# Sixteen products on zeros ahead of the first transposes, in place of ten

## The chip, the cores and the metric

The kernel runs on all 8 NeuronCores of one Trainium2 chip, each core on its own sequence. The metric is the device time of the slowest core, in microseconds (us). TensorE (PE) does matrix products and transposes, VectorE is DVE, ScalarE is ACT, GpSimd is POOL, and SyncE (SP) issues most of the transfers.

## The reference

For each of 8 sequences `x` of 512 rows and 128 columns, in float32:

```
x = x + 0.5 * ffn(layernorm(x))
x = x + attn(layernorm(x))
x = x + 0.5 * ffn(layernorm(x))

ffn(x):  h = silu(x @ w1.T * s1) * (x @ w2.T * s2)      # 128 -> 512, ternary weights
         h = gelu(h @ h1.T * t1); h = gelu(h @ h2.T * t2)   # 512 -> 512
         return h @ w3.T * s3                            # 512 -> 128
attn(x): 16 causal heads of width 8 with rotary positions, output product,
         residual, then a gated network of width 512 with residual
```

## The kernel before

Each core holds its sequence as four tiles of 128 rows and works on them as two halves, `j` = 0 and 1, of 256 rows. One program text per engine is written out by hand, in order, and the engines meet at semaphores. Nothing is scheduled by a planner: the order on TensorE is the order of the lines of its block.

The part that the change touches is the very beginning. SyncE asks for the input (`x<-in_x`) as its first transfer, then the two gated weights `raw_w1` and `raw_w2`, then the hidden weights. VectorE clears a PSUM bank, writes the small constants `zero16` and `ones`, and signals `dve_consts`; then it waits for the input, takes mean and variance of each half (L153, L157, L163), lets POOL raise the variance to the power -0.5 (L183), and writes the normalised rows `xn` (L192). TensorE waits for `dve_consts`, runs `pe_keep_clock(pe, "start")`, waits for the identity matrix that POOL makes, and transposes the first half of `xn` in two instructions (L250, `f1.pe_xT`). ScalarE copies the result out of PSUM (L287). Two more products on zeros (`"xT f"`) fill the time of that copy. Then come the products with the gated weights (L310), the gates on ScalarE and VectorE (L334, L340, L357, L380), and the hidden layer's products (L413), of which the first waits for the last low half that POOL computes at L380.

A product on zeros is one bf16 matmul that reads a single column of zeros, spread to a 128x128 weight and to 128x512 data, and writes PSUM bank 7. The code is

```python
def pe_keep_clock(pe, where, bank=CTX_BANK):
    zeros = zero16[:, 0:1]
    for _ in range(KEEP_CLOCK[where]):
        pe.matmul(psum[:, bank, :], zeros.to_broadcast([P, P]), zeros.to_broadcast([P, S]), start=True, stop=True)
```

and TensorE's block opens with

```python
pe.wait_ge(dve_consts, 1)
pe_keep_clock(pe, "start")
pe.wait_ge(ident_ready, 1)
f1.pe_xT(pe, "a", 0, ident[:, :])
pe_keep_clock(pe, "xT f")
```

Of the kernel before, what the change touches and what calls it, by code (L numbers as in the profile page):

```python
# [515 lines left out]
def score_units():  # L516
# [6 lines left out]
UNITS = score_units()  # L523
NU = len(UNITS)

KEEP_CLOCK = {"start": 10, "xT f": 2, "hT 0": 2, "qkv 1": 3, "hT 1": 2, "qkv 3": 5, "max": 6,
              "cT 0": 1, "wo 0": 2, "wo": 3, "xT ia": 4, "xT a": 4}
XT_AFTER = 1
Y_AFTER = 2
# [20 lines left out]
def build(nc, x_in, ffn_w12, ffn_h, ffn_w3, ffn_scales, ffn_s3, attn_qkvo, attn_w13, attn_w2, attn_norms,  # L550
          tables, out):
    with ExitStack() as ctx:
# [169 lines left out]
# [5 lines that stand above are left out]
# [706 lines left out]
```

## Time and profile before

| What | Value |
|---|---|
| Median of 3 timed runs | 147.82 us (147.79 to 148.28) |
| Time of the profiled execution | 148.45 us |
| Its span, slowest core (7), first to last instruction | 146.9 us |
| Spans of the other seven cores | 144.5 to 145.4 us |
| TensorE busy on core 7 | 130.7 us, 89% |
| ScalarE, VectorE, GpSimd busy on core 7 | 88.7, 81.5, 36.1 us |
| Share of TensorE in the chain that ended last | 77% |
| Products on zeros (L726) on core 7 | 44, busy 13.1 us |

### The profile page before, as it was taken

How to read it: one execution, taken by the hardware profiler on the slowest of the kernel's cores; microseconds unless marked ns; L12 is line 12 of the kernel's file. 1: busy time of each engine (PE TensorE's matmuls, PEld its weight loads, DVE VectorE, ACT ScalarE, POOL GpSimd, SP SyncE). 2: the span in 40 equal slices, each digit the busy share in tenths (PEclk: the TensorE clock that was granted, in tenths of full speed). 3: DMA queues.
4: the chain of work that ended last, by engine and by line, in shares of the span. 5: the costliest groups of instructions: out<-in, count | busy, mean ns of one | idle time of the engine just before them, and what ended most of it. 6: DMA issues, size and time to landing. Idle time of an engine off the chain costs nothing.

```text
span 146.9 us, 3238 instructions; the slowest of 8 cores (144.5 to 146.9 us)
## 1 busy us (share of the span) xinstructions
PE 130.7 (89%) x920; PEld 98.7 (67%) x920; DVE 81.5 (55%) x207; ACT 88.7 (60%) x196; POOL 36.1 (25%) x66
## 2 busy tenths in 40 slices
PE   4689979999888789999999999697699987999992
PEld 1168679999744465667557564445399755999992
DVE  1527986564488469989948911023564766553011
ACT  4025898851466599488738759673352258997520
POOL 6243760000445900013305124231300123300000
PEclk9968999999999999999999999999999999999999
DMA  1958003420200000000000000000000000000002
GB/s 55 262 199 265 9 4 93 146 86 8 68 0 2 0 4 2 0 0 0 4 2 0 0 4 0 0 4 0 0 2 4 0 0 7 0 4 4 4 0 71
DMA packets 2612, 4.84 MB, mean 33 GB/s; under 512 B 672, under 2 KB 1056, under 8 KB 2592
## 3 DMA queue, kind: packets, MB, share of 16 engines
q1 hardware_dynamic: 2448, 4.56, 10.0%
q8 instruction: 13, 0.21, 0.5%
q14 instruction: 7, 0.06, 0.1%
q10 hardware_dynamic: 144, 0.01, 0.1%
HBM read 4.30 MB, written 0.26 MB: 31 GB/s over the span
## 4 chain that ended last, share of the span: by engine, by line
PE 77%; issue 6%; ACT 6%; DVE 5%; DMA 2%; POOL 2%; DVEq 0%; ACTq 0%; POOLq 0%
PE psum L413 21%; PE psum L894 9%; PE psum L447 8%; PE psum L854 7%; PE psum L928 6%; PE psum L301 4%; PE psum L310 4%; PE psum L827 4%; DMA x<-in_x 2%; PE psum L856 2%; ACT wide L839 2%; PE psum L770 2%; PE psum L250 2%; PE psum L726 1%; PE psum L326 1%
## 5 line engine op out<-in xcount | busy, mean ns | idle before, releaser
L413 PE MATMUL psum<-wide,h 128*128 128x256 f32 x256 | 31.7, 284 | 1.5 <-POOL wide L380 1.1
L413 PEld LDWEIGHTS psum<-wide,h 128*128 128x128 f32 x256 | 30.9, 192 | 2.1 <-issue 2.1
L863 DVE TENSOR_REDUCE neg_max<-psum 128x1 f32<-128x384 f32 (+3 forms) x44 | 25.7, 637 | 4.5 <-PE psum L856 3.9
L905 ACT ACTIVATE place<-psum 128x512 f32<-128x512 f32 x40 | 22.3, 619 | 9.5 <-PE psum L894 9.2
L916 POOL TENSOR_SCALAR_AFFINE_SELECT place<-place 128x512 f32<-128x512 f32 x16 | 10.0, 635 | 35.3 <-ACT place L905 35.3
L854 PE MATMUL psum<-wide,qT 128*128 128x512 f32 (+1 forms) x44 | 18.0, 427 | 0.7 <-ACT qT L833 0.4
L894 PE MATMUL psum<-qT,wide 128*128 128x384 f32 (+2 forms) x64 | 17.9, 356 | 0.3
L726 PE MATMUL psum<-zero 128*128 128x512 bf16 x44 | 13.1, 423 | 2.0 <-DVE ones L1158 2.0
L183 POOL TENSOR_TENSOR ln_factor<-ln_base,exponent 128x2 f32<-128x2 f32 x8 | 5.6, 694 | 32.8 <-DVE ln_base L163 32.5
L437 ACT ACTIVATE hy<-psum,scales 128x256 f32<-128x256 f32 x16 | 7.6, 477 | 9.1 <-PE psum L413 8.9
L894 PEld LDWEIGHTS psum<-qT,wide 128*128 128x128 f32 x64 | 10.3, 192 | 3.1 <-issue 2.8
L856 PE MATMUL psum<-mask,ident 128*128 128x128 bf16 (+2 forms) x44 | 11.2, 254 | 0.0
L928 PE MATMUL psum<-place,V 128*16 128x256 f32 (+3 forms) x144 | 9.8, 404 | 1.1 <-ACT ctxs L945 1.1
L455 DVE TENSOR_TENSOR x<-x,psum 128x256 f32<-128x256 f32 x6 | 2.5, 421 | 14.4 <-PE psum L447 14.4
L334 ACT ACTIVATE place<-psum,scales 128x256 f32<-128x256 f32 x16 | 7.5, 469 | 4.9 <-PE psum L310 3.3
L357 DVE SCALAR_TENSOR_TENSOR place<-psum,scales,place 128x256 f32<-128x256 f32 x16 | 7.5, 481 | 5.2 <-PE psum L310 2.3
L854 PEld LDWEIGHTS psum<-wide,qT 128*128 128x128 f32 x44 | 8.3, 189 | 2.8 <-issue 2.5
L430 DVE TENSOR_TENSOR wide<-place,wide 128x256 fp32r<-128x256 f32 x16 | 6.8, 425 | 5.9 <-ACT place L424 5.9
L839 ACT ACTIVATE wide<-psum,tables 128x512 fp32r<-128x512 f32 x14 | 8.6, 715 | 1.7 <-PE psum L827 1.7
L380 POOL TENSOR_TENSOR wide<-place,wide 128x256 fp32r<-128x256 f32 x10 | 7.2, 731 | 9.2 <-ACT wide L340 9.2
L310 PE MATMUL psum<-place,raw_w 128*128 128x256 f32 x32 | 9.1, 439 | 0.2 <-ACT place L287 0.2
L726 PEld LDWEIGHTS psum<-zero 128*128 128x128 bf16 x44 | 4.6, 107 | 6.5 <-issue 4.6
(112 smaller groups left out, 208.0 us busy)
## 6 DMA issues: line engine op xcount, KB each, us to landing
raw_h<-in_ffn_h SPq DMA_DIRECT2D x4, 512.0 KB, 4.8
raw_w<-in_ffn_w SPq DMA_DIRECT2D x2, 256.0 KB, 4.2
place<-in_attn_w SPq DMA_DIRECT2D x2, 256.0 KB, 3.8
x<-in_x SPq DMA_DIRECT2D x1, 256.0 KB, 3.7
w<-in_ffn_w SPq DMA_DIRECT2D x1, 256.0 KB, 3.4
wa<-in_attn_qkvo SPq DMA_DIRECT2D x1, 256.0 KB, 3.4
iw<-in_attn_w SPq DMA_DIRECT2D x1, 256.0 KB, 2.8
out_x<-x SPq DMA_DIRECT2D x2, 128.0 KB, 1.8
```

The costliest lines, as they stand in the source:

```text
L310: pe.matmul(bank, w[:, c * P:(c + 1) * P], self.b.xTw[:, j], start=True, stop=True).then_inc(self.ring.filled, 1)
L413: last = pe.matmul(bank, w[:, k, cols], self.b.H[:, j, src, k, dp], start=(k == 0 and dp == HI), stop=(k == KC - 1 and dp == LO))
L447: last = pe.matmul(bank[:, i * P:(i + 1) * P], self.b.hy[:, j, k, i * P:(i + 1) * P], w[:, k, :], start=(k == 0 and i == 0), stop=(k == KC ...
L726: pe.matmul(psum[:, bank, :], zeros.to_broadcast([P, P]), zeros.to_broadcast([P, S]), start=True, stop=True)
L839: last = act.activation(kz[:, HG * c + r], M.bank(("kT", c)), ACT.Copy, scale=rows[:, r:r + 1])
L854: pe.matmul(heads, qT[:, c, i * P:(i + 1) * P], kz[:, HG * c + r0:HG * c + r0 + n, 0:width], start=True, stop=False)
L856: pe.matmul(heads[:, :, i * P:width], ident16[:, :], mask16[:, :].unsqueeze(1).to_broadcast([P, n, P]), start=False, stop=True).then_inc(X ...
L863: v.tensor_reduce(neg_max[:, c % 2, i, r0:r0 + n], seen, AX_X, ALU.max, negate=True).then_inc(X.read["dve"], 1)
L894: last = pe.matmul(bank[:, col:col + S - j * P if j != 3 else S], kz[:, HG * c + r, j * P:(j + 1) * P], qT[:, c, j * P:S], start=True, sto ...
L905: act.activation(PT[:, c % 2, u], psum[:, score_bank(n), :], ACT.Exp, scale=SCALE).then_inc(exps, 1)
L916: g.affine_select(out=view, in_=view, compare_op=ALU.is_ge, fill=0.0, base=0, pattern=[[0, HG], [1, P]], channel_multiplier=-1).then_inc(m ...
L928: last = pe.matmul(psum[SLOT * r:SLOT * r + NV, bank, first:past], V[:, j, HG * c + r, :], PT[:, c % 2, u, at + first:at + past], start=(j ...
```

## The change

The table `KEEP_CLOCK` gives the number of products on zeros at each place. One entry changes, that for the place ahead of the first transposes. No wait, buffer, transfer or other instruction changes.

```diff
-KEEP_CLOCK = {"start": 10, "xT f": 2, "hT 0": 2, "qkv 1": 3, "hT 1": 2, "qkv 3": 5, "max": 6,
+KEEP_CLOCK = {"start": 16, "xT f": 2, "hT 0": 2, "qkv 1": 3, "hT 1": 2, "qkv 3": 5, "max": 6,
               "cT 0": 1, "wo 0": 2, "wo": 3, "xT ia": 4, "xT a": 4}
```

## Rows read from the trace of the kernel before

**Rows 1.** Spans and mean granted clock of each core.

```profile
core 2: 144.5 us, clock 1.000
...
core 5: 144.8 us, clock 0.999
core 6: 145.4 us, clock 1.000
core 7: 146.9 us, clock 0.988
```

**Rows 2.** Chain that ended last, core 7: start, duration, what.

```profile
1.07 3.66 DMA x<-in_x
...
6.90 0.61 DVE xn L192 x2
...
7.65 0.42 PE psum L250 x2
```

**Rows 3.** Timeline of TensorE, core 7: start, duration, instruction, idle time before it.

```profile
1.95 3.94 PE L726 MATMUL psum<-zero 128*128 128x512 bf16 x10 [1.95 <-DVE ones L1158]
...
7.65 0.41 PE L250 MATMUL psum<-ident,xn 128*128 128x128 f32 x2 [1.76 <-DVE xn L192]
...
8.69 2.05 PE L310 MATMUL psum<-place,raw_w 128*128 128x256 f32 x4 [0.19 <-ACT place L287]
...
19.23 4.09 PE L413 MATMUL psum<-wide,h 128*128 128x256 f32 x32 [1.14 <-POOL wide L380]
```

**Rows 4.** Busy time in stretches of 1 us, core 7; PEclk is the granted clock.

```profile
8.00:9.00 1.00, 0.81 (x4) 0.34 (x2) 0.51 (x2) 0.39 (x1) 0.00 (x0) 0.84 0.80 307
9.00:10.00 1.00, 1.00 (x3) 0.82 (x3) 0.00 (x0) 0.02 (x1) 0.16 (x1) 0.50 0.41 168
...
12.00:13.00 1.00, 1.00 (x6) 0.90 (x5) 0.24 (x1) 0.78 (x2) 0.00 (x0) 0.95 0.76 201
```

**Rows 5.** Timeline of TensorE, core 6, the same columns as rows 3.

```profile
1.95 4.43 PE L726 MATMUL psum<-zero 128*128 128x512 bf16 x10 [1.95 <-DVE ones L1158]
7.72 0.41 PE L250 MATMUL psum<-ident,xn 128*128 128x128 f32 x2 [1.34 <-DVE xn L192]
...
8.76 1.10 PE L310 MATMUL psum<-place,raw_w 128*128 128x256 f32 x4 [0.19 <-ACT place L287]
...
17.63 1.09 PE L413 MATMUL psum<-wide,h 128*128 128x256 f32 x7 [1.14 <-POOL wide L380]
```

**Rows 6.** Weight loads of TensorE, core 6: the third and the tenth.

```profile
2.33 0.15 PEld L726 LDWEIGHTS psum<-zero 128*128 128x128 bf16 x1 [0.28 <-issue]
...
5.32 0.15 PEld L726 LDWEIGHTS psum<-zero 128*128 128x128 bf16 x1 [0.28 <-issue]
```

**Rows 7.** Weight load of TensorE, core 7: the tenth.

```profile
5.30 0.10 PEld L726 LDWEIGHTS psum<-zero 128*128 128x128 bf16 x1 [0.26 <-issue]
```

**Rows 8.** Timeline of TensorE, core 7, later: five products on zeros, next transposes.

```profile
44.75 1.25 PE L726 MATMUL psum<-zero 128*128 128x512 bf16 x5
45.84 0.38 PE L827 MATMUL psum<-ident,kx 128*128 128x128 f32 x2
```

**Rows 9.** Timeline of TensorE, core 2.

```profile
1.94 4.42 PE L726 MATMUL psum<-zero 128*128 128x512 bf16 x10 [1.94 <-DVE ones L1158]
6.82 0.63 PE L250 MATMUL psum<-ident,xn 128*128 128x128 f32 x2 [0.45 <-DVE xn L192]
7.27 0.61 PE L726 MATMUL psum<-zero 128*128 128x512 bf16 x2
```

**Rows 10.** Timeline of TensorE, core 5.

```profile
1.95 3.66 PE L726 MATMUL psum<-zero 128*128 128x512 bf16 x10 [1.95 <-DVE ones L1158]
7.16 0.41 PE L250 MATMUL psum<-ident,xn 128*128 128x128 f32 x2 [1.55 <-DVE xn L192]
```

**Rows 11.** Timeline of TensorE, core 3.

```profile
1.94 4.43 PE L726 MATMUL psum<-zero 128*128 128x512 bf16 x10 [1.94 <-DVE ones L1158]
7.30 0.41 PE L250 MATMUL psum<-ident,xn 128*128 128x128 f32 x2 [0.93 <-DVE xn L192]
```

## The prediction

> **What bounds the kernel now.** I read the view of all cores first. One core of eight is out of line: core 7 has a span of 146.9 us at a mean clock of 0.988, the next slowest is core 6 with 145.4 us at 1.000, and the fastest has 144.5 us [rows 1]. The metric is the slowest core, so 1.5 us of it belong to something that happened on core 7 alone.
>
> The chain that ended last says what sets the beginning. It runs through the input's transfer, 3.66 us, then VectorE's statistics, the normalised rows at 6.90, and the first transposes at 7.65 [rows 2]. TensorE is not the limit there: it ran its ten products on zeros from 1.95 to 5.89 and then sat idle for 1.76 us until `xn` was there [rows 3].
>
> Next the distance from the transposes to the end. Core 6 starts them at 7.72 and ends at 145.4, a distance of 137.7 us; core 2 starts at 6.82 and ends at 144.5, also 137.7; core 5 starts at 7.16 and ends at 144.8, 137.6 [rows 1, 5, 9, 10]. So whatever moves the first transposes of an undisturbed core moves its end by the same amount. Core 7 has 146.9 - 7.65 = 139.25 us, 1.57 us more than core 6's 137.68 [rows 1, 3, 5]. The extra is there early: from the transposes to the first hidden products (L413) core 7 takes 19.23 - 7.65 = 11.58 us, core 6 takes 17.63 - 7.72 = 9.91, a difference of 1.67 us [rows 3, 5].
>
> The view of stretches names the cause of that difference. On core 7 the granted clock is 0.84 in the stretch from 8 to 9 us, 0.50 from 9 to 10 and 0.95 from 12 to 13, so the half level of 1.2 GHz held from about 8.7 to about 12.1 [rows 4]. In it the first four gated products took 2.05 us against 1.10 on core 6 [rows 3, 5]. Ahead of the fall the engine had been idle for 1.76 us. The other gaps in front of the transposes are 1.34 us on core 6, 0.45 on core 2, 1.55 on core 5 and 0.93 on core 3, and none of these cores fell [rows 5, 9, 10, 11].
>
> **Why the gaps differ.** Two things vary from core to core. One is when the input lands; the transposes start anywhere from 6.82 to 7.72. The other is when the clock rises for the first time. Full-clock products on zeros follow each other at (45.84 - 44.75) / 5 = 0.218 us [rows 8]. At the start the weight loads of core 6, the third to the tenth, are (5.32 - 2.33) / 7 = 0.427 us apart, the half level [rows 6]. On cores 6, 2 and 3 all ten products ran like that, 4.42 to 4.43 us in all [rows 5, 9, 11]. On core 7 the tenth weight load at 5.30 took 0.10 us in place of 0.15, and the ten took 3.94 us: its clock rose at about 5.3 [rows 3, 7]. On core 5 the ten took 3.66 us: it rose some 0.6 us earlier still [rows 10]. On core 2 the transposes at 6.82 were still slow (0.63 us against 0.41) and the two products behind them at 7.27 normal: it rose at about 7.1 [rows 9]. An early rise thus makes the products end sooner and the gap longer.
>
> **The change part by part.** It adds six products and their six weight loads on TensorE, ahead of the transposes. It adds no wait, writes a bank that nobody is waiting for, and touches no other engine and no transfer. What is queued behind them is the pair of transposes, and for those wait ScalarE's copy and so everything else.
>
> On core 7 the six run at full clock: 5.89 + 6 x 0.218 = 7.20, before `xn` lets the transposes go at 7.65 [rows 3, 8]. They are hidden in the idle time and leave a gap of 0.45 us, no longer than core 2's, the shortest of those that no fall followed [rows 9]. Step one of the sum: the half-clock stretch does not come, worth 1.57 us. Its bounds are 0 (the gap is not the cause) and 1.67 (the difference at L413). I take 1.57 because it is the difference at the end.
>
> On a core whose clock rises late they are not hidden in full. With n products at 0.427 and the rest at 0.218, sixteen end at 1.95 + 0.427 n + 0.218 (16 - n). A rise at 6.4, just behind the tenth product, is n = 10.4 and gives 7.61; the rise at 7.1 seen on core 2 is n = 12.1 and gives 7.97 [rows 6, 8, 9]. Core 3 would go from 7.30 to between 7.6 and 8.0 (it had risen by 7.30, n = 12.5 at most, so 8.06 is its bound), core 2 from 6.82 to 7.97 [rows 9, 11]. But these are the cores with time to spare: core 2 would end at 7.97 + 137.7 = 145.65, less about 0.2 since its transposes would now run at full clock, so 145.45. Core 6 starts its transposes at 7.72 now and would go to 7.72 or as far as 7.97, 0 to 0.25 us later [rows 5]. Step two: the slowest of eight cores starts its transposes at 7.7 to 8.0; I take 7.82, 0.1 us behind core 6's, because it is a maximum over eight cores.
>
> Where the rise comes sets this step, so a rule is weighed here. The trace has the first rise anywhere from ahead of the tenth product to about 7.1 [rows 7, 9]. The Trainium skill (TensorE: Matmul & The Clock Gate, Part 1) says that it depends on where the kernel starts and that one kernel measured 6, 11 or 14 cold matmuls; this trace agrees with the spread. Fourteen cold products would end the sixteen, as an estimate from that page's count, at 8.36 us, and the sum would come to 147.6.
>
> The sum: a span of 7.82 + 137.68 = 145.5 us for the slowest core, which is 1.4 below the profiled 146.9. The profiled execution took 148.45 us, 1.55 above its span, so I expect 145.5 + 1.55 = **147.05 us**.
>
> How that stands to the timed runs: their median, 147.82, is 0.63 below the profiled time, and no run is below 147.79. A chip in which no core fell would, with the same 1.55, have shown 145.4 + 1.55 = 146.95. Runs of 147.79 to 148.28 are spans of 146.24 to 146.73, just what a core gives that fell and had its transposes at 7.0 to 7.5 (7.0 + 137.68 + 1.57 = 146.25). I conclude that nearly every run has some core that falls, not always the one with the latest input. The forecast is 0.77 us, 0.52%, below that median. A measurement of this kernel can tell about 0.5% from no change, so the effect lies right at what can be told.
>
> **The rivals.**
>
> A, the forecast: the falls go, the slowest core's transposes are at 7.7 to 8.0. 146.9 to 147.3 us. Chance 0.62.
>
> B, the falls stay. Core 5 had a gap of 1.55 us and did not fall, core 7 had 1.76 and did; the two are so near that the gap's length alone may not decide. If the fall comes from something else in the first 9 us, such as the gap of 0.19 us in front of L310 or where the clock's rise lay, then the six products buy nothing and the time stays at 147.8, the hold on other cores being below the fallen core's end. For it: a single fallen core is all the trace has. Against it: it is the core with the longest gap. Chance 0.20.
>
> C, the hold eats the gain. If the rise comes later than on any core of this trace, more of the sixteen are slow; all sixteen slow would end at 1.95 + 16 x 0.427 = 8.78, a span of 146.46 and 148.0 us, with the falls gone. Against it: no core of the trace rises after about 7.1. 147.3 to 148.0 us. Chance 0.09.
>
> D, slower. The timed runs had no fall to lose, and what lies around the span is 147.82 - 145.4 = 2.4 us in them. Then only the hold counts: 0.25 us gives 148.07, all sixteen slow (1.06 us behind 7.72) gives 148.88. It passes 0.5% when the sixteen end at 7.72 + 0.74 = 8.46, that is a first rise at about 8.1. For it: the profiled time is above the median by 0.63 us, as if the fall were a rarity. Against it: a chip without a fall ought then to be 1.5 below, not 0.6. Chance 0.09, of which 0.07 beyond 0.5%.
>
> **How the numbers follow.** The predicted time is A's. The range reaches down to 146.7, 0.2 below A's lower end, as the input's landing varies by some tenths, and up to 148.1, which holds B, C and D's mild half. A's own range is 146.9 to 147.3. Faster by over 0.5% is anything below 147.08: of A's 0.62 I give it 0.48, since timed runs of before may well lie higher than 147.82 again as one did. Within 0.5%: the remaining 0.14 of A, 0.20 of B, 0.09 of C, 0.02 of D, together 0.45. Slower: 0.07.
>
> **What the changed kernel's profile would show.** The products on zeros at the start count sixteen and end between 7.0 and 8.0 on every core. The gap in front of the first transposes is below 0.8 us everywhere, and zero on cores with an early input, where the transposes start right behind the last product. No core has a granted clock of 0.50 between 8 and 13 us, and all spans lie between 145.0 and 145.8 us: a narrower field, its lower end risen by 0.5 and its upper end fallen by 1.3. Transposes to end stays 137.7 us. The prediction is wrong if a core falls to 0.50 though its gap was short (B), if products on zeros end after 8.1 (C), or if the kernel before, measured again beside it, shows no fallen core and the same time (D).

## The result, and the profile after

| Kernel | Median us | Lowest to highest | Runs |
|---|---|---|---|
| ten products (before) | 147.84 | 147.70 to 148.28 | 6 |
| sixteen products (after) | 147.12 | 146.92 to 147.25 | 6 |

The ratio is 0.9945 with a 95% interval of 0.9929 to 0.9961: 0.72 us or 0.55% less. The prediction had 147.05 us and 0.52% less. The highest of the runs after lies below the lowest of the runs before. Here and below medians, ratios and counts leave out executions classed as slow: four in which cores of a die ran throttled for most of the time, at 157.8 to 159.1 us, and four without that, at 149.6 to 150.0 us.

The view of all cores, after; it answers to [rows 1]:

```profile
core 0: 144.3 us, clock 1.000
core 1: 144.6 us, clock 1.000
core 2: 145.3 us, clock 1.000
core 3: 144.9 us, clock 1.000
core 4: 145.4 us, clock 1.000
core 5: 145.3 us, clock 1.000
core 6: 145.0 us, clock 1.000
core 7: 144.5 us, clock 1.000
```

No core is out of line. The profiled execution took 146.92 us, 1.5 above its slowest span, the same remainder as before. The stretch that stood at a granted clock of 0.50 [rows 4] is at full clock; core 4, stretches of 1 us, columns as in [rows 4]:

```profile
8.00:9.00 1.00, 0.82 (x5) 0.32 (x4) 0.21 (x1) 0.38 (x1) 0.00 (x0) 1.00 0.95 385
9.00:10.00 1.00, 0.99 (x5) 0.85 (x6) 0.00 (x0) 0.22 (x1) 0.89 (x1) 1.00 0.30 119
```

That figure alone proves little, as e1 below shows. The durations do: the first four gated products take 1.10 us on core 4, and on each of the other seven cores. The chain of core 4 now begins with the products on zeros where the input's transfer stood in [rows 2]:

```profile
1.95 6.21 PE psum L726 x16
8.17 0.23 PE psum L250 x2
...
8.48 0.39 ACT place L287
...
9.01 1.10 PE psum L310 x4
```

TensorE's timeline on the slowest core (4), the one with the longest gap (2) and the one that starts its transposes first (0), to be set beside [rows 3, 5, 9]:

```profile
1.95 6.21 PE L726 MATMUL psum<-zero 128*128 128x512 bf16 x16 [1.95 <-DVE ones L1158]
8.01 0.38 PE L250 MATMUL psum<-ident,xn 128*128 128x128 f32 x2
...
18.01 0.74 PE L413 MATMUL psum<-wide,h 128*128 128x256 f32 x4 [1.26 <-POOL wide L380]
```

```profile
1.94 5.31 PE L726 MATMUL psum<-zero 128*128 128x512 bf16 x16 [1.94 <-DVE ones L1158]
7.88 0.41 PE L250 MATMUL psum<-ident,xn 128*128 128x128 f32 x2 [0.63 <-DVE xn L192]
...
17.93 0.74 PE L413 MATMUL psum<-wide,h 128*128 128x256 f32 x4 [1.28 <-POOL wide L380]
```

```profile
1.95 4.98 PE L726 MATMUL psum<-zero 128*128 128x512 bf16 x16 [1.95 <-DVE ones L1158]
6.88 0.41 PE L250 MATMUL psum<-ident,xn 128*128 128x128 f32 x2
```

The sixteen end anywhere from 6.9 to 8.2 us, according to when the clock rises. The longest gap is core 2's 0.63 us. Core 4 is **held** by its own products, that is, its transposes wait for them and not for the input: there is no idle time in front of them, and VectorE had written `xn` by 7.21:

```profile
6.61 0.60 DVE L192 TENSOR_SCALAR xn<-x,ln_mv,ln_factor 128x128 f32<-128x128 f32 x2
```

Cores 2 and 4 take 10.05 and 10.00 us from the transposes to the first hidden product and 137.4 us to the end (145.3 - 7.88, 145.4 - 8.01), where core 6 of the kernel before took 9.91 and 137.7 [rows 1, 5].

### The profile page after: what moved, and what is told of

Same layout as the page of the kernel before. It is cut to its first block, busy times and chain, and to the rows that moved or that the text cites. A ratio compares the mean times of both kernels' runs of the same rounds, so it can differ in the third digit from the quotient of the medians.

```text
span 145.4 us, 3247 instructions; the slowest of 8 cores (144.3 to 145.4 us)
## 1 busy us (share of the span) xinstructions
PE 130.9 (90%) x923; PEld 98.3 (68%) x926; DVE 81.4 (56%) x207; ACT 88.4 (61%) x196; POOL 36.1 (25%) x66
## 4 chain that ended last, share of the span: by engine, by line
PE 78%; ACT 9%; issue 5%; DVE 4%; POOL 2%; DVEq 0%; ACTq 0%; POOLq 0%
PE psum L413 22%; PE psum L894 9%; PE psum L447 8%; PE psum L928 6%; PE psum L726 6%; PE psum L854 5%; ACT wide L839 5%; PE psum L301 4%; PE psum L310 3%; PE psum L827 3%; PE psum L326 2%; PE psum L856 2%; PE psum L770 2%; PE psum L250 1%; PE psum L327 1%
## 5 line engine op out<-in xcount | busy, mean ns | idle before, releaser
L726 PE MATMUL psum<-zero 128*128 128x512 bf16 x47 | 14.6, 447 | 2.1 <-DVE ones L1158 2.0
L726 PEld LDWEIGHTS psum<-zero 128*128 128x128 bf16 x50 | 5.5, 111 | 7.9 <-issue 5.9
L856 PEld LDWEIGHTS psum<-mask,ident 128*128 128x128 bf16 x44 | 4.2, 96 | 7.0 <-issue 4.7
```

The lines of the kernel that those rows point to most:

```text
L856: pe.matmul(heads[:, :, i * P:width], ident16[:, :], mask16[:, :].unsqueeze(1).to_broadcast([P, n, P]), start=False, stop=True).then_inc(X ...
```

## The experiments

Each kernel was timed beside the kernel before on the same chip. Ratios compare runs of one set; differences in us between kernels of different sets are less sure. Beside each time the span and the mean granted clock of all eight cores were kept. They fall into two groups, so I call a core **outlying** when its span is over 145.75 us; in the kernel before, no other core ends later than 145.7, and all but one by 145.4.

The three sets of runs of the kernel before that came with the experiments hold 89 runs. In 81 of them some core is outlying, and these take 147.43 to 148.68 us; in 8 none is, and these take 146.47 to 147.22. Of the 157 outlying cores 51 have a mean clock of 0.988, like core 7 in [rows 1], with spans of 146.5 to 147.1. The other 106 have a mean clock near 1.000 and spans of 145.9 to 146.8. The prediction knew only the first kind. I call these cores **fallen**. Three more runs of the kernel before, left out of these counts, take 149.56 to 149.91 us: their slowest core has a span of 148.0 to 148.4, one with a mean clock of 0.988 and two of 1.000. So either kind can cost more than the figures above.

**e1, the added instructions without their time.** Edit on the kernel before:

```diff
 pe_keep_clock(pe, "start")
+for _ in range(6):
+    pe.matmul(psum[:, CTX_BANK, 0:1], zero16[:, 0:1].to_broadcast([P, P]), zero16[:, 0:1], start=True, stop=True)
```

> Ten full products on zeros as before, then six of a single column: the same number of TensorE instructions as the changed kernel, nearly none of its added time. Theory 1 (the gain is a half-clock stretch on one core that no longer comes, because the gap ahead of the transposes is filled): the gap is still there, so some core still falls to 0.50 in most runs, spans of fallen cores stay near 146.3 to 146.9 us, and the time is 147.5 to 147.9 us; only what the shifted program text gives (transposes to end 137.4 in place of 137.7 us, seen in the changed kernel) comes off. Theory 2 (the gain is that shift of the program text and not the clock): the whole gain is here, 147.1 us.

Measured: 147.75 us, ratio 0.9974 (0.9944 to 1.0004), an outlying core in 11 of 12 runs, and 146.36 us in the twelfth. I had expected fallen cores in most runs; four have one, and seven have only cores of the second kind. So the gain is not the shifted text: theory 2 falls. The count shows it (no run of the changed kernel has an outlying core); the ratio alone would not, as its interval reaches down to 0.9944. The text's own part is there, though. TensorE on core 5, which is not disturbed and has a span of 144.2 us:

```profile
6.82 0.41 PE L250 MATMUL psum<-ident,xn 128*128 128x128 f32 x2 [0.31 <-DVE xn L192]
...
16.86 2.41 PE L413 MATMUL psum<-wide,h 128*128 128x256 f32 x18 [1.27 <-POOL wide L380]
```

From transposes to first hidden product it takes 10.04 us and to the end 144.2 - 6.82 = 137.4, the changed kernel's figures, with the products' time as before.

This profile also caught the second kind of outlier. Core 0 has a span of 146.1 us. TensorE's timeline on it, and below on core 6, which lost nothing (144.8 us):

```profile
1.95 4.43 PE L726 MATMUL psum<-zero 128*128 128x512 bf16 x10 [1.95 <-DVE ones L1158]
6.17 0.34 PE L1267 MATMUL psum<-zero 128*128 128x1 bf16 x6
7.39 0.66 PE L250 MATMUL psum<-ident,xn 128*128 128x128 f32 x2 [0.87 <-DVE xn L192]
7.84 1.06 PE L726 MATMUL psum<-zero 128*128 128x512 bf16 x2
8.69 2.01 PE L310 MATMUL psum<-place,raw_w 128*128 128x256 f32 x4
10.51 0.41 PE L250 MATMUL psum<-ident,xn 128*128 128x128 f32 x2
```

```profile
1.94 4.42 PE L726 MATMUL psum<-zero 128*128 128x512 bf16 x10 [1.94 <-DVE ones L1158]
6.16 0.34 PE L1267 MATMUL psum<-zero 128*128 128x1 bf16 x6
7.41 0.41 PE L250 MATMUL psum<-ident,xn 128*128 128x128 f32 x2 [0.90 <-DVE xn L192]
```

On core 0 the transposes take 0.66 us and the four gated products 2.01, the half level; only the second half's transposes at 10.51 have their full-clock 0.41. This core's clock had never risen: its products ran out at about 6.5, and the rise came after 10 us. I call such a core **unrisen**. The gap alone does not make one: core 6 ran the same products and waited 0.90 us against 0.87, and its transposes were at full clock. What else decides it is not shown. The granted clock of the same core in the stretch from 9 to 10 us:

```profile
9.00:10.00 1.00, 1.00 (x3) 0.81 (x3) 0.00 (x0) 0.04 (x1) 0.08 (x1) 1.00 0.79 324
```

It reads 1.00, although three matmuls in a fully busy microsecond, as in the 0.50 row of [rows 4], and the durations above say half clock.

**e2, the time without most of the instructions.** Edit:

```diff
-KEEP_CLOCK = {"start": 10, ...
+KEEP_CLOCK = {"start": 8, ...
 ...
 pe_keep_clock(pe, "start")
 pe.wait_ge(ident_ready, 1)
+for _ in range(2):
+    pe.matmul(psum[:, CTX_BANK, :], zeros[:, 0:1].to_broadcast([P, P]), zeros[:, 0:1].to_broadcast([P, S]), start=True, stop=True)
```

> Eight bf16 products on zeros and two float32 ones, which take as long as four each: ten instructions as before, the length of sixteen. Theory 1: no core falls to 0.50 between 8 and 13 us, the slowest span is that of the changed kernel plus 0.3 us for the unshifted text, 145.6 to 146.0, and the time is 147.1 to 147.5 us. Theory 2: as before, 147.8 us.

Measured: 147.33 us, ratio 0.9944 (0.9918 to 0.9970). No core fell in 11 runs. Six have a core at 145.8 to 145.9; in the profile that is core 5, held by its own products, and 145.8 at the end:

```profile
5.31 3.07 PE L1268 MATMUL psum<-zeros 128*128 128x512 f32 x4
8.22 0.38 PE L250 MATMUL psum<-ident,xn 128*128 128x128 f32 x2
```

In the trace a float32 product is two instructions, so this kernel has twelve pairs of weight load and product, and not ten. Its cores still take 9.9 us to the first hidden product, as before, but 137.4 to 137.7 to the end, on average 137.5, so up to half of the text's 0.3 us is in this kernel too. The filled time with that small part gives the ratio of the change, 0.9944 against 0.9945.

**e3 and e4, thirteen and twenty products.** Edits: the entry `"start"` is 13 and 20.

> Thirteen products ahead of the transposes. They end at 6.4 us on a core whose clock rises at 5.3 and at 7.3 on one that rises at 7.1. Theory 1: no core is held beyond 7.3, the gap on early risers is up to 1.3 us, so falls are rarer than before but not gone; runs without a fall come at 146.8 to 147.0 us, runs with one at 147.5 or more; median 147.1. Rival (the fall has nothing to do with the length of the gap): as many falls as before, median 147.7.

> Twenty products. With a first rise at 5.3 to 7.1 us they end at 7.9 to 8.8, behind every core's xn. Theory 1 with the hold as sized in the prediction: no falls, each core's transposes start when the products end, slowest near 8.8, span 146.2, time 147.7 us, that is 0.6 above the changed kernel. Rival (the hold costs little because later waits absorb it): 147.1 us.

Measured: thirteen 146.76 us, ratio 0.9918 (0.9882 to 0.9954), no outlying core in 10 runs. I had expected 147.1 and some falls, and there was none. Twenty took 147.99 us, ratio 0.9997 (0.9970 to 1.0025), no fallen core in 12 runs, but in each run the slowest core is above 145.75. In its profile core 5 starts its transposes behind the twentieth product and ends at 146.1:

```profile
8.64 0.38 PE L250 MATMUL psum<-ident,xn 128*128 128x128 f32 x2
```

That is 137.5 us from transposes to end, within 0.1 of cores that are not held. Four products more than sixteen cost 0.87 us (147.99 - 147.12, from two sets of runs), which is four times the full-clock 0.218 of [rows 8]; I had expected 0.6. A held core loses all that it is held by, so the rival of e4 falls.

**e5 and e6, the input late on purpose, with ten and with sixteen.** Edit on either kernel; the scratch tile is used by nothing else:

```diff
 dve.wait_ge(loaded["x"], 16)
+for _ in range(2):
+    v.memset(scratch_late[:, _], 0.0)
```

> Ten products as before, but VectorE clears a scratch tile twice (0.5 us each) between the landing of the input and its statistics, so that xn and the first transposes come 1.0 us later on every core and the gap grows to 1.5 to 2.8 us. Theory (the length of the gap decides, by a fall of the clock or by a first rise that is missed): nearly every run has several cores 1.3 to 1.7 us behind the rest, slowest span 147.6 to 148.2, time 149.1 to 149.7 us, that is 1.0 for the delay and some more for the clock. Rival (the clock's loss is a matter of chance and not of the gap): as many outlying cores as in the kernel before, time 1.0 above before.

> The same delay of 1.0 us with sixteen products. They end at 7.0 to 8.0 us, xn now comes at 7.9 to 8.7: nothing is held, and the gap is 0 to 1.6 us. Theory: no or few outlying cores, slowest transposes at 8.7, span 146.1 us, time 147.7 us, 1.5 us or more below the delayed kernel with ten. Rival: no difference between ten and sixteen but for chance.

Measured: ten 149.78 us, ratio 1.0129 (1.0094 to 1.0165); sixteen 147.46 us, ratio 0.9965 (0.9939 to 0.9990). The same delay costs 1.7 us with ten products and 0.3 with sixteen, and the distance between the two grows from 0.72 us to 2.32 (149.78 - 147.46). With ten every run has outlying cores, up to all eight. In the profile:

```profile
core 0: 148.0 us, clock 1.000
core 1: 145.4 us, clock 1.000
core 2: 147.2 us, clock 0.988
core 3: 148.0 us, clock 1.000
core 4: 148.2 us, clock 1.000
core 5: 146.9 us, clock 0.988
core 6: 147.3 us, clock 0.988
core 7: 146.8 us, clock 0.988
```

Both kinds stand side by side. Core 5 had the clock early (the ten take 3.82 us), waited 2.31 us and fell; core 0 had not got it (4.42 us for the ten), waited 1.71 and stayed at half, its transposes at 0.66 us. Core 1 lost nothing. Cores 5, 0 and 1:

```profile
1.95 3.82 PE L727 MATMUL psum<-zero 128*128 128x512 bf16 x10 [1.95 <-DVE ones L1159]
8.08 0.41 PE L250 MATMUL psum<-ident,xn 128*128 128x128 f32 x2 [2.31 <-DVE xn L192]
...
9.12 2.05 PE L310 MATMUL psum<-place,raw_w 128*128 128x256 f32 x4
```

```profile
1.94 4.42 PE L727 MATMUL psum<-zero 128*128 128x512 bf16 x10 [1.94 <-DVE ones L1159]
8.08 0.66 PE L250 MATMUL psum<-ident,xn 128*128 128x128 f32 x2 [1.71 <-DVE xn L192]
...
9.38 2.03 PE L310 MATMUL psum<-place,raw_w 128*128 128x256 f32 x4
```

```profile
7.97 0.41 PE L250 MATMUL psum<-ident,xn 128*128 128x128 f32 x2 [1.60 <-DVE xn L192]
```

The unrisen cores are the slowest here, 148.0 to 148.2 us against 146.8 to 147.3: on core 0 even the second half's transposes, at 11.20, took 0.64 us, so its rise came later than that. With sixteen no core is above 146.2, and the spans from 145.75 up are, in the profile, those of cores whose transposes simply start late, at 8.5. That the loss has nothing to do with the gap is out. The two kinds depend on it differently, though. Over the profiles of all kernels here, every core whose clock rose before its transposes and that waited 1.76 us or more in front of them fell, and none that waited 1.60 or less did. The unrisen cores waited 0.87, 1.69, 1.71 and 1.85 us, while core 1, with the same ten slow products and 1.60, had risen. What else decides for them, perhaps when the rise is due on that core, is not shown.

**e7, e9 and e11, twelve, eleven and twelve again; e10, sixteen again.** Edits: the entry `"start"` alone.

> Twelve products end at 6.2 us for a rise at 5.3, at 7.1 at the latest. Theory: the gap on early risers is up to 1.5 us, near that of the cores of the kernel before that did not lose the clock; outlying cores come back in some runs. Median 146.8 if they are under half of the runs, 147.8 if over. Rival (thirteen is no special point, falls go with any number above ten): 146.7 us without a single outlying core.

> Eleven products end at 5.9 to 6.7 us. Theory: what counts is whether products on zeros last until the first rise and whether the gap stays short. With ten they end at 6.3 on late risers, with twelve at 7.1; eleven ends at 6.7, ahead of the latest rises, so that a first rise can still be missed, and the gap of an early riser is 0.2 us shorter than with ten. Outlying cores in a third to two thirds of the runs, median 147.3, with runs at both 146.5 and 147.8. Rival (a sharp edge right above ten): no outlying core, 146.6 us.

> The changed kernel once more, beside the others. Theory: no outlying core, 147.1 us, held by 0.3 to 0.6 us against eleven or twelve without a fall.

> Twelve products once more, beside sixteen on the same chip. Theory: at most one run in ten with an outlying core, 146.6 to 146.8 us, 0.3 to 0.5 below sixteen.

Measured, all against the kernel before of the same set:

```
products  median us  ratio   interval          runs with an outlying core
11        147.53     0.9977  0.9937 to 1.0017   6 of 11
12        146.62     0.9905  0.9871 to 0.9939   0 of 8
12 again  146.70     0.9927  0.9903 to 0.9952   0 of 12
13        146.76     0.9918  0.9882 to 0.9954   0 of 10
16 again  147.14     0.9955  0.9931 to 0.9979   0 of 12
20        147.99     0.9997  0.9970 to 1.0025  12 of 12, none fallen
```

With eleven the runs are in two heaps, 146.59 to 146.93 and 147.53 to 148.57, and of its outlying cores one fell and the others show a mean clock of 1.000. So the edge lies between eleven and twelve, sharper than I had expected of e7: its rival named the result, 146.7 us without an outlying core, but not the rule that any number above ten would do. Twelve products end at 7.2 us on a core without the clock, just ahead of the usual transposes. Core 2 of e11:

```profile
1.94 5.28 PE L726 MATMUL psum<-zero 128*128 128x512 bf16 x12 [1.94 <-DVE ones L1158]
7.37 0.56 PE L250 MATMUL psum<-ident,xn 128*128 128x128 f32 x2 [0.15 <-DVE xn L192]
7.77 0.60 PE L726 MATMUL psum<-zero 128*128 128x512 bf16 x2
```

Its clock rises under the transposes (0.56 us, between the 0.66 of half and the 0.41 of full), the next two products are at full clock, and it ends at 145.1. Twelve on the same chip and in the same set as sixteen is 0.44 us faster (146.70 against 147.14), and it is faster than both kernels of this study.

**e8, thirteen spread by events of the input.** Edit:

```diff
-KEEP_CLOCK = {"start": 10, ...
+KEEP_CLOCK = {"start": 8, "moments": 3, "factor": 2, ...
 ...
 pe_keep_clock(pe, "start")
+pe.wait_ge(ln[0].moments, 1)
+pe_keep_clock(pe, "moments")
+pe.wait_ge(ln[0].factor_ready, 1)
+pe_keep_clock(pe, "factor")
```

> Eight products at the start, three more once the mean and variance of the first half are there, two more once its factor is there: thirteen in all, spread by events of the input instead of in one block. Theory: on a core whose input is late they fill the gap where it is, on a core whose input is early they hold the transposes by less than 0.3 us. No outlying cores, slowest span 145.1 to 145.4, time 146.6 to 146.9 us, at or a little below thirteen in one block (146.76). Rival (several short gaps cost the clock as one long one does): outlying cores in most runs, 147.8 us.

Measured: 146.77 us, ratio 0.9920 (0.9895 to 0.9944), no outlying core in 11 runs. It works as expected and is no better than thirteen in one block, as there is hardly a gap left to distribute. Its rival, that several short gaps cost the clock as well, was hardly put to the test: in the profile only core 0 has a gap between the groups, of 0.32 us.

## Why the prediction was right, step by step

**The loss goes: right, with half of its cause unseen.** That filling the gap removes a half-clock stretch is shown by e2 (filled time alone gives the ratio), e1 (text alone does not) and e5 with e6. But the prediction took every disturbed core for one that had risen and fallen, and concluded that nearly every run has such a core: this step was wrong. Runs of before had a fallen core in 43 of 89. In 38 more the only outlying cores were of the second kind. That these are unrisen cores is read from their mean clock near 1.000 and their spans; the durations that prove it were seen on one core of e1 and three of e5. The profile before had no such core, and its view of the clock would not have shown one. The sum held because sixteen products end this second loss as well, which the prediction had not foreseen: that part is luck. Rival B, that the fall has another cause than the gap, is ruled out by e5 and e6.

**The hold: the step was sized too small, by about 0.2, and put on the wrong core.** I had the slowest core's transposes at 7.82; core 4 had them at 8.01. I had taken the slowest core for one with a late input, held by 0 to 0.25 us. Core 4 was slowest for its late rise. Core 7 of before started its transposes 0.14 us after `xn` [rows 2], so core 4 could have started at about 7.35, an estimate, and was held by some 0.66. The bound was wrong too: I took core 2's rise at 7.1 for the latest. In e10 core 4 took 6.54 us for its sixteen, and its fifteenth and sixteenth weight loads are

```profile
7.45 0.15 PEld L726 LDWEIGHTS psum<-zero 128*128 128x128 bf16 x1 [0.28 <-issue]
7.88 0.11 PEld L726 LDWEIGHTS psum<-zero 128*128 128x128 bf16 x1 [0.28 <-issue]
```

so its clock rose at about 7.9, some fourteen products in, and its transposes started at 8.33. The Trainium skill (TensorE: Matmul & The Clock Gate, Part 1) has 6, 11 or 14 cold matmuls for one kernel, cold meaning at half clock; this trace agrees with the last as an upper end. For a start at 8.36 the prediction's sum gave 147.6 us; this run took 147.23, as its distance to the end was 137.4 (145.7 - 8.33) and not 137.68. The time stayed at 147.27 or below in all 18 runs of sixteen products.

**The distance to the end: off by 0.3, in the other direction.** I carried 137.68 us over; it measured 137.4. e1 shows that the six added pairs of instructions do this by themselves: 0.13 us is lost ahead of the first hidden products and some 0.4 gained later. The other entries moved it too: most undisturbed cores take 137.5 to 137.7 with eleven to thirteen products, and all take 137.3 to 137.5 with twenty. What in the text's position does it is open. Hold and distance cancel, 8.01 + 137.4 = 145.4 against my 7.82 + 137.68 = 145.5: that the number came out within 0.1 us is in part luck.

**What lies around the span** is 1.5 to 1.6 us in every run of every kernel, so rival D, whose 2.4 us of the timed runs was its base, is out.

**The signs.** No core at 0.50 and every gap below 0.8 us came out (0.63 at most). The products did not all end between 7.0 and 8.0 us: by their rows they end at 6.86 on core 1 (1.94 + 4.92) and at 8.16 on core 4 (1.95 + 6.21). The latter is past 8.1, the sign that I had given for rival C, and in e10 it is 8.49. The late rise that C named is therefore real; its price was overrated, as no time reached 147.3. The lower end of the spans did not rise by 0.5 us: core 0 ends at 144.3. Its clock rose before 5, its products ended at about 6.9, and the shorter distance took off the rest.

## What to carry to other kernels

Filler ahead of a wait has two jobs, to keep the engine busy up to the first rise of the clock and to keep the gap behind it short. These runs show the two losses and that enough products end both; they do not part the two jobs. Count the losses over many runs and all cores, since one profile shows one draw of when the input lands and when the clock rises: here eleven lost in half of the runs and twelve in none of twenty. What is beyond that is paid for by the core whose transposes it holds up: 0.44 us for four products more (146.70 to 147.14), and 0.87 for another four (147.12 to 147.99). When the slowest of eight cores is the metric, a loss that strikes one core in five is there in nine runs of ten.

## What was not expected of the hardware

A core can run at half clock with a granted clock of 1.00 in the view, until its first rise: 2.01 us for four products that take 1.10 at full clock, on core 0 of e1. That core had been idle for only 0.87 us.

Six further pairs of instructions that take next to no time moved the distance from transposes to end by 0.3 us on undisturbed cores: from 137.6 to 137.7 in the kernel before to 137.3 to 137.5 in the changed one, and in e1 on every core with transposes at full clock.

The first rise was seen from about 4.6 us to about 7.9, and after 10 us on unrisen cores, though all began their products at 1.95. The 4.6 is an estimate from core 1 of the changed kernel: sixteen products in 4.92 us are some six slow ones.
